# A new order of the first stages of a four-layer graph kernel, with the second group's x loaded earlier

**Profile.** One profiled execution on the slowest core, in us unless ns is written; L12 is line 12 of the kernel. 1 busy time (PEld: TensorE's weight loads), 2 busy tenths in 40 slices (PEclk: granted clock), 3 DMA queues, 4 the chain that ended last, 5 costly groups with the idle time before them and its releaser, 6 DMA issues.

```text
span 254.3 us, 5319 instructions; the slowest of 8 cores (253.4 to 254.3 us)
## 1 busy us (share of the span) xinstructions
PE 238.0 (94%) x1968; PEld 221.6 (87%) x1968; DVE 196.8 (77%) x559; ACT 153.2 (60%) x407; POOL 130.7 (51%) x160
## 2 busy tenths in 40 slices
PE   7898978899999999999999999999999999999971
PEld 7787767699999989999999999789899998799970
DVE  1168797999998687996798767978877756797585
ACT  2258988793586797759955568473462356434420
POOL 2234637459522254690462999878855460025511
PEclk9999999999999999999999999999999999999996
DMA  5889930000050000200000700000000000000211
GB/s 128 216 259 231 325 151 0 3 0 4 0 169 0 3 0 4 82 4 0 0 3 1 250 0 0 4 0 0 3 0 0 3 0 3 0 3 3 82 41 41
DMA packets 6889, 12.81 MB, mean 50 GB/s; under 512 B 592, under 2 KB 4688, under 8 KB 6736
## 3 DMA queue, kind: packets, MB, share of 16 engines
q1 hardware_dynamic: 6864, 12.48, 16.1%
HBM read 11.43 MB, written 1.05 MB: 49 GB/s over the span
## 4 chain that ended last, share of the span: by engine, by line
PE 63%; ACT 15%; DVE 10%; POOL 8%; issue 3%; DVEq 0%; POOLq 0%; ACTq 0%
PE bank L1179 14%; PE bank L1181 13%; PE bank L1180 13%; PE bank L1173 10%; ACT prob L666 6%; PE bank L1516 4%; PE bank L1168 3%; PE bank L1286 2%; POOL X L547 2%; POOL X L549 2%; DVE hid_lo L833 1%; POOL maskT L582 1%; POOL rstd L514 1%; ACT xT_full L627 1%; ACT L688 1%
## 5 line engine op out<-in xcount | busy, mean ns | idle before, releaser
L510 POOL TENSOR_SCALAR var<-mv 128x2 f32<-128x2 f32 x16 | 3.8, 236 | 53.5 <-DVE mv L821 47.3
L538 POOL TENSOR_TENSOR prob<-prob,share_e 128x1024 f32<-128x1024 f32 x8 | 17.0, 2129 | 22.0 <-DVE share_e L933 22.0
L666 ACT ACTIVATE prob<-prob,shift_e 128x128 f32<-128x128 f32 x64 | 24.8, 393 | 0.4 <-DVE shift_e L924 0.3
L688 ACT ACTIVATE hid_lo_full<-bank,cols 128x256 f32<-128x256 f32 x32 | 13.4, 470 | 12.9 <-PE bank L1181 12.8
L735 ACT ACTIVATE X<-X,offset,rstd 128x256 f32<-128x256 f32 x28 | 15.3, 595 | 8.9 <-POOL offset L518 8.9
L817 DVE BATCH_NORM_STATS2 stats<-X 128x6 f32<-128x256 f32 x44 | 16.5, 418 | 5.0 <-DMA cols<-in_cols 4.4
L1179 PE MATMUL bank<-xT_hi,w_lo 128*128 128x256 f32 x64 | 18.8, 294 | 0.1
L1179 PE MATMUL bank<-n2T_hi,w_lo 128*128 128x256 f32 x64 | 18.7, 292 | 0.2
L1179 PE MATMUL bank<-w_hi,hid_lo 128*128 128x256 f32 x64 | 18.5, 290 | 0.0
L1181 PE MATMUL bank<-w_hi,hid_hi 128*128 128x256 f32 x64 | 18.0, 282 | 0.0
L1180 PE MATMUL bank<-w_lo,hid_hi 128*128 128x256 f32 x64 | 18.0, 281 | 0.0
(11 more groups left out here) (182 smaller groups left out, 925.9 us busy)
## 6 DMA issues: line engine op xcount, KB each, us to landing
w_lo_full<-in_w SPq DMA_DIRECT2D x11, 512.0 KB, 5.8
first_raw<-in_w SPq DMA_DIRECT2D x2, 512.0 KB, 5.5
w_hi_full<-in_w SPq DMA_DIRECT2D x2, 512.0 KB, 5.9
rows<-in_rows SPq DMA_DIRECT2D x1, 1024.0 KB, 6.0
out_rows<-X SPq DMA_DIRECT2D x3, 256.0 KB, 2.2
X<-in_x SPq DMA_DIRECT2D x2, 256.0 KB, 4.5
X<-in_x SPq DMA_DIRECT2D x1, 512.0 KB, 4.9
adj_in<-in_adjT SPq DMA_DIRECT2D x1, 512.0 KB, 4.3
```

Of the source, the lines that this page charges most:

```text
L538: pool.tensor_tensor(p_, p_, share.unsqueeze(2).broadcast_to([P, HEADS, P]), ALU.mult).then_inc(ev["prob"], 1)
L666: last = act.activation(p_, p_, ACT.Exp, bias=shift[:, h:h + 1], scale=-1.0, accum_out=total[:, h:h + 1])
L688: last = act.activation(hid_of(g, p)[0][:, j, :], bank[6][:, j * TOK:(j + 1) * TOK], ACT.Gelu, bias=col("b1", 2 * p + j))
```

**Starting point.**

| | before |
|---|---|
| median of the runs | 256.12 us |
| time of the profiled execution | 256.13 us |
| span of its slowest core (core 2) | 254.3 us |
| spans of all cores | 253.4 to 254.3 us |
| granted clock of TensorE, by core | 0.988 to 0.994 |
| busy: PE, DVE, ACT, POOL | 94%, 77%, 60%, 51% |

**Task.**

```python
# L0, encoder layer
nx = ln(x); q, k, v = nx @ wq + bq, nx @ wk + bk, nx @ wv + bv        # 8 heads of 32
bias = where(adj > 0, 0.1 * adj * adj, -inf)
x1 = x + softmax(q @ k.T / sqrt(32) + bias) @ v @ wo + bo
x = x1 + gelu(ln(x1) @ w1 + b1) @ w2 + b2
# L1, two rounds
for l in range(2):
    attn = softmax(where(adj == 0, -1e10, q @ k.T / sqrt(128)))
    x = ln(x + where(adj == 0, 0, attn) @ x @ Wc[l].T)
# L2
x = ln(x + softmax(where(adj == 0, -inf, x @ Wq @ (x @ Wk).T / 16)) @ (x @ Wv) @ Wo + bo)
# L3, labels 1..4 averaged over neighbours, then a gated update
out = relu(concat_d(mean over neighbours with label d of x) @ Wd.T + bd)
r, z = sigmoid(out @ Wri.T + x @ Wrh.T + ...), sigmoid(out @ Wzi.T + x @ Wzh.T + ...)
n = tanh(out @ Wni.T + r * (x @ Wnh.T))
x = ln((1 - z) * n + z * x)
```

**Change tried.** The second group's x becomes the fourth load, ahead of the first adjacency; up to four loads, in place of three, are in flight while fewer than six have been issued. The columns get a semaphore of their own, `cols_landed`, so that the statistics of the first x wait for x alone. The first `warm` piece has 9 products in place of 12, and the `warm` pieces stand elsewhere among the first products of PE. The lists of POOL, ACT, DVE and PE are in a new order from their start to about the last encoder group; on ACT `exps1:0` now stands ahead of `q:1` and `k:1`. `shares_0` and `shares_1` make the factor with one `tensor_scalar` for each graph in place of one `scalar_tensor_tensor` for both.

```diff
--- before.py
+++ after.py
@@ -18,8 +18,9 @@
 LAYERS = 3
 HID = 3
 IN_FLIGHT = 3
-
-WARM = [12, 4, 4, 4, 4]
+FIRST = 6
+
+WARM = [9, 4, 4, 4, 4]
 
 WHOLE = [0, 1]
 
@@ ORDER @@
     "sp":
-        "load_x:0 load_cols:0 load_w:0 load_adj:0 load_rows:0 load_w:1 load_x:1 load_adj:1 load_x:2 load_w:2 load_w:3 "
+        "load_x:0 load_cols:0 load_w:0 load_x:1 load_adj:0 load_rows:0 load_w:1 load_adj:1 load_x:2 load_w:2 load_w:3 "
...
     "pool":
-        "root1:0 x_plus_bo:0 root1:1 x_plus_bo:1 root1:2 probs0:0 x_plus_bo:2 probs1:0 root1:3 split_hi:4 split_hi:5 "
-        "probs0:1 probs1:1 root2:0 split_hi:6 x1_plus_b2:0 probs0:2 split_hi:7 root2:1 probs1:2 split_hi:8 split_hi:9 "
-        "gate_biases:0 x1_plus_b2:1 split_hi:10 x_plus_bo:3 root2:2 probs0:3 probs1:3 split_lo:10 root_0:0 affine_0:0 "
+        "root1:0 root1:1 x_plus_bo:0 x_plus_bo:1 root1:2 probs0:0 probs1:0 root1:3 split_hi:4 split_hi:5 probs0:1 "
+        "probs1:1 split_hi:6 split_hi:7 root2:0 split_hi:8 probs0:2 x_plus_bo:2 root2:1 probs1:2 x1_plus_b2:0 "
+        "split_hi:9 probs0:3 x1_plus_b2:1 probs1:3 root2:2 x1_plus_b2:2 x_plus_bo:3 root_0:0 root2:3 affine_0:0 "
...
     "act":
-        "nxT:0 q:0 edges:0 k:0 edges:1 nxT:1 exps0:0 q:1 k:1 exps1:0 split_hi:2 split_hi:3 nxT:2 split_hi:0 split_hi:1 "
-        "probT_act0:0 probT_act1:0 exps0:1 att:0 exps1:1 q:2 k:2 probT_act0:1 probT_act1:1 exps0:2 att:1 n2T:0 nxT:3 "
-        "exps1:2 gelu0:0 gelu1:0 gelu2:0 probT_act0:2 q:3 k:3 gelu3:0 probT_act1:2 n2T:1 att:2 gelu0:1 exps0:3 gelu1:1 "
+        "nxT:0 edges:0 q:0 k:0 edges:1 nxT:1 exps0:0 exps1:0 q:1 split_hi:2 split_hi:3 split_hi:0 k:1 split_hi:1 "
+        "probT_act0:0 nxT:2 probT_act1:0 exps0:1 att:0 q:2 exps1:1 k:2 probT_act0:1 probT_act1:1 exps0:2 att:1 nxT:3 "
+        "n2T:0 exps1:2 gelu0:0 q:3 k:3 gelu1:0 probT_act0:2 gelu2:0 gelu3:0 probT_act1:2 n2T:1 exps0:3 att:2 gelu0:1 "
...
     "dve":
-        "stats1:0 apply1:0 edge_bias:0 masks:0 stats1:1 apply1:1 peaks0:0 peaks1:0 stats1:2 v:0 shares0:0 edge_bias:1 "
-        "apply1:2 stats1:3 shares1:0 split_lo:2 split_lo:3 v:1 nx_split:2 probT_dve0:0 peaks0:1 probT_dve1:0 split_lo:0 "
-        "peaks1:1 split_lo:1 shares0:1 split_lo:4 shares1:1 x1:0 probT_dve0:1 apply1:3 peaks0:2 probT_dve1:1 apply2:0 "
-        "peaks1:2 split_lo:5 n2_split:0 nx_split:3 shares0:2 v:2 x1:1 shares1:2 split_lo:6 split_lo:7 hid_split0:0 "
+        "stats1:0 apply1:0 edge_bias:0 masks:0 stats1:1 apply1:1 peaks0:0 stats1:2 edge_bias:1 v:0 peaks1:0 shares0:0 "
+        "stats1:3 apply1:2 shares1:0 split_lo:2 split_lo:3 split_lo:0 probT_dve0:0 peaks0:1 probT_dve1:0 nx_split:2 v:1 "
+        "apply1:3 peaks1:1 shares0:1 split_lo:1 x1:0 shares1:1 probT_dve0:1 peaks0:2 probT_dve1:1 peaks1:2 apply2:0 "
+        "split_lo:4 nx_split:3 n2_split:0 shares0:2 split_lo:5 x1:1 split_lo:6 v:2 v:3 split_lo:7 hid_split0:0 "
...
     "pe":
-        "warm:0 warm:2 nx_turned:0 q:0 warm:1 k:0 warm:3 scores:0 v:0 nx_turned:1 q:1 warm:4 k:1 fuse:0 nx_turned:2 "
-        "fuse:1 v:1 probs_turned0:0 scores:1 probs_turned1:0 attend:0 q:2 wo:0 k:2 probs_turned0:1 scores:2 "
-        "probs_turned1:1 v:2 attend:1 n2_turned:0 nx_turned:3 wo:1 up0:0 q:3 k:3 probs_turned0:2 up1:0 v:3 up2:0 "
-        "down0:0 up3:0 probs_turned1:2 scores:3 n2_turned:1 down1:0 attend:2 up0:1 down2:0 down3:0 wo:2 up1:1 down0:1 "
-        "turned_0:0 up2:1 down1:1 up3:1 q_0:0 n2_turned:2 down2:1 scores_0:0 down3:1 y_0:0 probs_turned0:3 turned_0:1 "
+        "warm:0 warm:2 nx_turned:0 warm:1 q:0 warm:3 k:0 scores:0 v:0 nx_turned:1 q:1 fuse:0 warm:4 fuse:1 k:1 "
+        "probs_turned0:0 scores:1 nx_turned:2 probs_turned1:0 v:1 attend:0 q:2 wo:0 k:2 probs_turned0:1 scores:2 "
+        "probs_turned1:1 v:2 attend:1 nx_turned:3 n2_turned:0 wo:1 v:3 q:3 up0:0 k:3 up1:0 scores:3 probs_turned0:2 "
+        "up2:0 down0:0 up3:0 probs_turned1:2 n2_turned:1 down1:0 attend:2 down2:0 down3:0 up0:1 turned_0:0 wo:2 up1:1 "
+        "q_0:0 probs_turned0:3 y_0:0 down0:1 up2:1 down1:1 up3:1 probs_turned1:3 scores_0:0 down2:1 down3:1 n2_turned:2 "
...
@@ -354,7 +355,7 @@
             def __getitem__(self, event):
                 return self.ev[event]
 
-        landed = sems("first_x_landed second_x_landed x_landed first_adj_landed adj_landed first_rows_landed fused_psum w_hi w_hi_pool w_lo w_lo_pool setup_done")
+        landed = sems("first_x_landed cols_landed second_x_landed x_landed first_adj_landed adj_landed first_rows_landed fused_psum w_hi w_hi_pool w_lo w_lo_pool setup_done")
         w_landed = {first: nc.alloc_semaphore(name=f"w{first}_landed") for first in sorted(set(LANDING.values()))}
         ev = sems(
             "mv1 rstd1 nx_done edges edge_bias_done mask_done nxT_psum nxT_full nxT_lo qk_psum v_psum qk_done v_done "
@@ -422,7 +423,7 @@
             issued = []
 
             def load(dst, src, sem):
-                before = [sem_before for i, sem_before in enumerate(issued[:len(issued) - IN_FLIGHT + 1]) if sem_before not in issued[i + 1:]]
+                before = [sem_before for i, sem_before in enumerate(issued[:len(issued) - (IN_FLIGHT + (len(issued) < FIRST)) + 1]) if sem_before not in issued[i + 1:]]
                 if before:
                     sp.wait_ge(before[-1], 16 * issued.count(before[-1]))
                 issued.append(sem)
@@ -447,7 +448,7 @@
                 load(adjT_in[:, :, :, :], adjT_g.rearrange("g k b p -> k g b p"), landed["adj_landed"])
 
             def load_cols(g):
-                load(cols[:, :], cols_dram, landed["first_x_landed"])
+                load(cols[:, :], cols_dram, landed["cols_landed"])
 
             def load_rows(g):
                 if g.group == 0:
@@ -494,7 +495,7 @@
                                pattern=[[-1, P]], channel_multiplier=1).then_inc(landed["setup_done"], 1)
 
             def gate_biases(g):
-                pool.wait_ge(landed["first_x_landed"], 32)
+                pool.wait_ge(landed["cols_landed"], 16)
                 rows_landed(pool)
                 for i, name in enumerate(("r_b", "z_b")):
                     last = pool.tensor_tensor(gate_sum[:, i, :], col(name, 0, C), col(name, C, C), ALU.add)
@@ -638,7 +639,7 @@
             def nxT(g):
                 act.wait_ge(ev["nxT_psum"], g.now)
                 if g.group == 0:
-                    act.wait_ge(landed["first_x_landed"], 32)
+                    act.wait_ge(landed["cols_landed"], 16)
                 wait(act, ev["qk_psum"], 2 * (g.before - 1))
                 wait(act, ev["v_psum"], g.before - 1)
                 scaled_columns(nxT_of(g)[0], front(g)[0], ev["nxT_full"], "ln1_g", "ln1_b")
@@ -899,7 +900,7 @@
 
             def stats1(g):
 
-                dve.wait_ge(landed[("first_x_landed", "second_x_landed", "x_landed", "x_landed")[g.group]], 32 if g.group == 0 else 16)
+                dve.wait_ge(landed[("first_x_landed", "second_x_landed", "x_landed", "x_landed")[g.group]], 16)
                 norm_stats(norms["_e1"], ev["mv1"], g)
 
             def apply1(g):
@@ -990,7 +991,9 @@
                     dve.reciprocal(inv, total).then_inc(dve_step, 1)
                     dve.wait_ge(dve_step, own.next())
 
-                    dve.scalar_tensor_tensor(out=share, in0=shift, scalar=-score_scale[n] * MASKED / 2, in1=inv, op0=ALU.is_lt, op1=ALU.mult).then_inc(dve_step, 1)
+                    for b in range(PAIR):
+                        last = dve.tensor_scalar(share[:, b:b + 1], shift[:, b:b + 1], -score_scale[n] * MASKED / 2, inv[:, b:b + 1], ALU.is_lt, ALU.mult)
+                    last.then_inc(dve_step, 1)
                     share_step[n, g.group] = own.next()
                 return piece
```

**After the run.** The edit cost 1.1% of the run time.

| | before | changed |
|---|---|---|
| median | 256.12 us | 258.65 us (258.57 to 260.27) |
| ratio to before | 1 | 1.0108, 95% interval 1.0074 to 1.0142 |
| span of the profiled execution's slowest core | 254.3 us | 256.9 us (core 0) |
| spans of all cores | 253.4 to 254.3 us | 254.0 to 256.9 us |
| granted clock by core | 0.988 to 0.994 | 0.984 to 0.991 |

The kernel became slower by 1.1%, and the cores drew apart: 2.9 us between the fastest and the slowest, where it was 0.9 us.

The account below looks back on a forecast made before the run. TensorE was taken as the limit from 52 us on, with an earlier front kept almost one for one. Terms 0.8 + 1.4 - 0.1 = 2.1 us gained gave 254.0 us, range 252.6 to 256.2 us.

Parts of the forecast that it names:

- The step that failed: From 52 us on TensorE is the limit (59.38 of 60 us busy), so an earlier front is kept almost one for one.
- the identity products: At the start on TensorE: three products fewer are six records, worth 0.8 us; x's turn can start at about 7.5 us.
- ScalarE's order: In the front, the second graph's exponentials directly follow the first's, up to 2.5 us earlier, of which 1.4 us kept.
- the form of the row factor in the later attention: Factor by graph adds eight VectorE instructions of about 0.16 us, just behind the front; cost taken as 0.1 us.
- A semaphore of its own for the first x: At the start: the separate signal gives nothing beyond the 0.8 us, since the identity products still end last.
- the second x arrives earlier: In the front's loads: the second x comes earlier, but its turn was not waiting for it; no gain counted.
- The strongest way to the other side: TensorE's clock late or falling in the front: 4.7 us cost less 2.1 gained, 258.7 us; slower by over 0.5%: 0.10.

Follow-up runs that it names:

- run 20: Not a follow-up run: in "it came to run 20 us later" the word is a verb, said of the GpSimd subtraction in the changed kernel's new list.
- both repairs: The changed kernel with four GpSimd pieces moved (chunk 10's splits to about 77 us) and the load rule's bound kept from going below zero: 254.26 us, ratio 0.9935.

**Why the prediction was wrong.**

**The main cause.** The time rose by 1.1%, from 256.12 to 258.65 us, since the new order moved a long GpSimd subtraction (the low part of a weight chunk, 128x1024 elements, 2.83 us) from about 93 us to 114.5 us. There it met VectorE's cast of 128x512 elements from SBUF to SBUF, which took 2.61 us in place of 0.41, just ahead of a result that TensorE needed. GpSimd's next piece, a cast that had moved from 110 to 117 us, lengthened VectorE's next subtraction from 0.69 to 1.41 us. TensorE stood still for 2.6 us on every core, and on six of eight its granted clock was at the half level for a while around or behind the end of that. Moved down in the kernel before, with the gate biases (some 2 us of GpSimd work) ahead of it and nothing else changed, the same subtraction cost 2.1 us (258.06 us). With it and three neighbouring GpSimd pieces moved up in the changed kernel, so that it ran at 77 us, the time was 255.60 us, and together with a repaired load rule 254.26 us, 0.65% faster than before.

**The sum, core by core.** The medians of the two dies (cores 0 to 3 and 4 to 7) were 253.9 and 253.7 us of span before. Cores that waited for no load took 251.9 to 252.2 us with the GpSimd pieces at 77 us; 0.7 us of wait is left in them, so the front alone is worth about 2.4. Such a core of the changed kernel took 254.0 us where its clock held (core 5) and 255.5 us where it fell (core 3): the wait costs 1.9 us more than what is left of it at 77 us, and the clock 1.5. Core 0 waited for weights too, began its first turned probabilities 1.2 us after core 5, and took 256.9 us, the slowest. So 253.8 less 2.4 for the front, plus 2.6 for the wait, 1.5 for the clock and about 1.4 for late loads; the last term is what is left over, beside the 1.2 us read from the front. A second measure of the clock's share: eight products of the identity with itself, whose output nobody reads, put into the gap of the changed kernel, kept the clock up and brought 258.65 to 256.78 us, 1.9 us less.

**The step that failed.** The prediction said that TensorE is the limit from 52 us on, so that whatever the front hands over is kept almost one for one. It read this from TensorE's busy time in the kernel before, 59.38 of 60 us from 70 to 130 us. That row describes the old order of GpSimd, and the change rewrote GpSimd's list up to about 120 us. The prediction costed three places (the identity products, ScalarE's order, the form of the row factor in the later attention) and took the rest of the new lists as free. What was kept of a front some 2.4 us earlier was nothing: the wait of 2.6 us took it back. The new list puts the subtraction behind the last group's `x1_plus_b2` and the gate biases, and it came to run 20 us later. That row says how full TensorE is, and not how far VectorE's results lie ahead of it, and under 1 us of idle time cannot hide a wait of 2.6 us.

**The front.** Its terms held up in sum and not in parts. Three identity products fewer were priced at 0.8 us, by the faster records behind them; the piece became 1.24 us shorter (6.74 to 5.50 us). But the first graph's exponentials started only 0.3 us earlier on the slowest cores (19.96 to 19.66 us). A semaphore of its own for the first x was said to give nothing, since the identity products end last. They now end at 7.08 us, before the 7.35 at which the normalized x was ready in the kernel before; it is now ready at 6.59 us. The two edits were not tried apart. The second graph's exponentials were forecast up to 2.5 us earlier, of which 1.4 kept: they now begin 3.1 us after the first graph's, in place of 5.6. With both repairs the first turned probabilities start at 27.2 to 28.3 us on the cores, against 29.5 to 30.7 before: about 2.2 us, near the 2.1 of the forecast; in the changed kernel itself, with its late loads, at 27.2 to 29.8 us. The form of the row factor was forecast to cost 0.1 us just behind the front. Its pieces run from 92 us on, in no place that the sum was about, and no wait of TensorE is put down to them. The new form is not only a cost: of the eight old instructions, 128x2 elements with two inputs in SBUF, six took 0.16 us, and two, beside a long GpSimd instruction, 1.23 and 0.47. The sixteen new ones, with one such input and the other as a factor by row, took 0.20 to 0.22 each, two pairs of them beside GpSimd instructions with two inputs in SBUF. What that is worth in time was not tried.

**The load rule.** The statement that the second x arrives earlier passed over the third load. For it, the slice that lists the loads to wait for has the end -1 and is not empty, so the first weights were issued at 3.67 us in place of 1.71. Direct waits of TensorE for loads, none before, came to 1.9 us on the slowest core of the changed kernel, and they vary from core to core. ScalarE waited for the second adjacency too, 2.7 us on that core against 0.3 on core 3, and TensorE stands behind it. With the rule repaired alone the medians of the dies in the profiled execution fell by 1.0 and 1.2 us, and the kernel, which goes by its slowest core, took 258.96 us, so this is not the main cause. With the subtraction out of the way it is what remained: 255.60 us without the repair, 254.26 with it.

**The strongest way to the other side.** The prediction gave 258.7 us for it, close to the time measured, by another route: a clock that falls in the front for want of identity products. In 8.5 to 25 us the granted clock was 1.00 on the slowest core. The clock did fall there, at about 119 us, for an idle stretch that had another origin. The number was right by chance. The route itself is real on one core: on core 7 ScalarE waited 3.3 us for the second adjacency, TensorE then 2.4 us for ScalarE, and the granted clock was 0.79 in 17 to 25 us. That core kept its clock at 117 us and took 256.1 us, not the longest. No other core of that execution shows it, and it was not tried apart.

**Whether the collision is a lock.** In the trace of the changed kernel and of every kernel after it, the VectorE instruction that became slow began during this GpSimd subtraction and ended 0.3 to 0.6 us after it. The kernel before has both orders, on its core 0:

```profile
91.77 1.23 DVE L993 SCALAR_TENSOR_TENSOR share<-shift,inv 128x2 f32<-128x2 f32 x1
92.91 1.21 DVE L847 TENSOR_TENSOR w_lo<-w_lo_full,w_hi 128x1024 fp32r<-128x1024 f32 x1
```

```profile
91.08 1.90 POOL L538 TENSOR_TENSOR prob<-prob,share_e 128x1024 f32<-128x1024 f32 x1 [3.87 <-DVE share_e L933]
92.93 3.45 POOL L602 TENSOR_TENSOR w_lo<-w_lo_full,w_hi 128x1024 fp32r<-128x1024 f32 x1
```

A VectorE instruction of two elements in each partition took 1.23 us in place of 0.16 and ended with the GpSimd product that had begun before it. And where VectorE's long subtraction began 0.02 us ahead, it kept its 1.21 us, and the GpSimd subtraction took 3.45 us, 1.05 more than the 2.40 of its shortest run. The Trainium skill, SBUF — State Buffer, section "Who interferes with whom", says that VectorE's casts in a 2-port mode, and its instructions with two SBUF inputs against a GpSimd instruction that reads SBUF, contend for a shared port pair, and that the one that comes second is blocked in full. The traces agree: the cast took 2.61 us and a subtraction with both inputs in SBUF 2.72, while VectorE's copies and additions of 128x512 elements from PSUM kept to 0.65 to 0.69 us in all runs. That the ports are the means was not tried apart from the times.

**What to carry to other kernels.**

Where one engine is full in the profile before, ask of every piece that the diff moves on any other engine which VectorE work it will lie beside in its new place, whether that work is of the kinds that were held up here (casts from SBUF to SBUF, instructions with two inputs in SBUF), and what waits for it; a long GpSimd instruction belongs where VectorE has slack, and moving it to another tight spot only moves the wait (2.6 us at 117 us became 2.1 us at 92 us). On eight cores the metric is the slowest one, so a wait that comes on some cores only is paid in full: read the spans of all cores, not the mean. Work out a slice or an index with a moving bound by hand for its first few values.

**What was not expected of the hardware.**

An idle stretch of 2.6 us of TensorE brought a stretch at half clock on six of eight cores, and on two, with the same wait, it did not; with 2.1 us it was so on five of eight, and with 1.7 us on none. The fall does not always wait for the work to resume: on core 0 it came 0.6 us before, on core 3 about 1.2 us after. Filling most of the 2.6 us with products that nobody reads, and leaving 0.8 us idle, kept the clock at 1.00 on all eight. The Trainium skill, TensorE: Matmul & The Clock Gate, section "Why this matters for your kernels", advises against idle gaps between bursts of matmuls for that reason. The trace agrees in kind, but here gaps shorter than those that the section warns of were enough: 2.6 and 2.1 us.

The GpSimd subtraction itself took 2.40 to 2.85 us in these runs, and 3.45 us where a VectorE subtraction had begun just ahead of it, so its price depends on its neighbour as well.
